# Twelve slots instead of eight for fetched expert rows, with loading semaphores merged

## Chip, cores and metric

The kernel runs on one core of one Trainium2 chip. The metric is the time of one execution in microseconds (us), the median of several runs; lower is better. The core has five engines with queues of their own: TensorE (PE, whose weight loads are listed as PEld), VectorE (DVE), ScalarE (ACT), GpSimd (POOL) and SyncE (SP, which here only issues DMAs).

## What is computed

A transformer block over x of 4 batches x 1024 positions x 128 features: a modulated layer norm, linear-attention-like heads with a decay mask, a gated output, and then a mixture of experts in which each of the 4096 tokens goes to its two best of eight experts. Cut to what matters here:

```python
logits = jnp.einsum('nd,ed->ne', xf, Wg)            # 4096 tokens, 8 experts
top_logits, top_idx = jax.lax.top_k(logits, 2)
top_w = jax.nn.softmax(top_logits, axis=-1)
h = jax.nn.gelu(jnp.einsum('nd,ehd->neh', xf, W1) + b1[None], approximate=False)
all_out = jnp.einsum('neh,edh->ned', h, W2) + b2[None]
selected = jnp.take_along_axis(all_out, top_idx[:, :, None], axis=1)
out = jnp.sum(selected * top_w[:, :, None], axis=1)
x = x + gb * out
```

## The kernel before, in words

The work is written out by hand, one instruction stream per engine, with semaphores between them. It has three parts.

Attention runs over 8 chunks x 4 batches (32 steps). While it runs, the tokens of finished chunks are routed: POOL sends each token's row, with its weight and its target row, to a buffer in HBM called `expert_in`, sorted by expert (indirect DMAs, L759).

The expert phase runs over 71 tiles of 128 rows. For tile t:

- SP fetches 128 rows of `expert_in` into slot t % 8 of the ring `xt`, which lies in the tile `state` (`fetch`, L428 to L433). It first waits until tile t - 8 has been scattered, since the scatter reads its row addresses out of the same slot.
- PE transposes the slot (`x_transpose`, L1712, three tiles ahead of the tile that it finishes), DVE copies the transpose out (L1335) and the expert's first weights in (L1329), PE does the first product (`up`, L1721, one tile ahead), ACT the gelu (L634), PE the second product (`down`, L1732).
- DVE adds the bias (L1342) and multiplies by the token's weight out of the slot (L1351), into slot t % 8 of the ring of results `ys`, which lies in `kp`. The bias add waits until tile t - 8 has been scattered.
- POOL scatters the result to `expert_out` in HBM (L823), with the row addresses in the slot of `xt`.

Per tile PE has the order x_transpose(t + 3), up(t + 1), down(t). The list of tiles comes in three parts: tiles 0 to 32, 33 to 40 and 41 to 70. SP waits for each part (`meta` 1, 2, 4), and for the sends that belong to it (`c_sc0` to `c_sc2`), before it fetches the part's first tile. During the expert phase the last two chunks are still being routed: DVE has their ranking and the lists, POOL their sends (at tiles 11 to 18 and 27 to 30), and ACT issues nine small DMAs that pad the regions (tiles 29 to 33, after `meta` 3). From tile 60 on ACT loads finished outputs back from `expert_out` (512 KB each), and from tile 62 on DVE adds them to x, one instruction per tile; the rest follows after the last tile, and SP writes the chunks out.

Semaphores of loads at the start and in attention: `w_mask` (the mask's half of the constants, L394), `w_out` (L396, waited for in `gates(1)`), `w_wo` (L395, waited for in `gates(0)`), `cb` (DVE's broadcast of the conditioning, L897, waited for by PE at L1477), `ww` and `wb` (the experts' weights and second bias, waited for before the expert phase).

Of the kernel before, what the change touches and what calls it, by code (L numbers as in the profile page):

```python
# [16 lines left out]
I32 = mybir.dt.int32  # L17
# [5 lines left out]
B, L, D = 4, 1024, 128  # L23
P = 128
NC = L // P
NT = B * NC
DE = 256
# [3 lines left out]
E, HID = 8, 512  # L31
# [11 lines left out]
FT = (2 * B * L + E * (P - 1)) // P  # L43
RING = 8
AFF = 8
KNOWN = 6
# [78 lines left out]
def build(nc, x, small, weights, rows, W_out, W1T, W2T, b2, wmod, consts, out):  # L125
    ctx = ExitStack()
    with ctx:
# [143 lines left out]
        def plan(width):  # L271
# [14 lines left out]

        xt = state[:, :, :, :].rearrange("p b h w -> p (b h w)")[:, 0:RING * XW].rearrange("p (u w) -> p u w", u=RING)
        ys = kp[:, :, :].rearrange("p b (u d) -> p (b u) d", d=D)
# [9 lines left out]

        names = ("w w_k w_c w_mod w_modr w_mask w_out w_wo x_in0 x_in1 x_in2 sigE sigR ce cr cb mp mc mcb mg fold bp bc1 half_ok g1 "
                 "a_st a_mv a_ve a_rs a_y a_m a_st2 a_mv2 a_ve2 a_rs2 a_z a_zT a_za "  # L300
                 "pqk pvp mx vv vp d e ep1 sp sum eps r rk k2 ka kb k1 kf kw tq tk qT qt qw kt sc pm fs o u dl st "
                 "oc g dn av gg tg gt y yc "
                 "b_out n_st n_mv n_ve n_mn n_rs n_yt n_xt n_x n_at n_zt n_pr n_af n_zT n_za "
                 "ww wb init c_r c_hT c_hs c_lg c_l c_m8 c_i8 c_if c_pk "
                 "c_us c_gap c_e2 c_w c_ps c_pl c_cnt c_di c_id c_sc0 c_sc1 c_sc2 "
                 "tile meta padd "
                 "f_xp f_xT f_ws f_m1 f_h f_m2 f_yb f_y o_v o_x "
                 + " ".join(f"f_xt{u} f_sc{u}" for u in range(RING)) + " " + " ".join(f"o_ld{c}" for c in range(KNOWN + len(LATE))))
        s = {n: sem("s_" + n) for n in names.split()}
# [74 lines left out]
        def _(sp):  # L384
# [8 lines left out]
            sp.dma_start(bqk[:, :], rows[:, 0:2 * DE]).then_inc(s["w_k"], 16)  # L393
            sp.dma_start(cst[:, C_MASK:], consts[:, C_MASK:]).then_inc(s["w_mask"], 16)  # L394
            sp.dma_start(wo_sb[:, :, :], W_out.rearrange("(h k) d -> k h d", h=2)).then_inc(s["w_wo"], 16)  # L395
            sp.dma_start(rowst[:, :], rows[:, 2 * DE:]).then_inc(s["w_out"], 16)  # L396
            for c in range(2, NC):
# [16 lines left out]
            def expert_weights(i):  # L414

                at = slice(i % E * HID, (i % E + 1) * HID)
                if i < 2 * E:
                    sp.dma_start((w1T, w2T)[i // E][:, at], (W1T, W2T)[i // E][:, at]).then_inc(s["ww"], 16)
                else:
                    sp.dma_start(b2_bc[:, :], b2.rearrange("e d -> (e d)").partition_broadcast(P)).then_inc(s["wb"], 16)  # L420

# [6 lines left out]
            def fetch(t):  # L428
                r = sp.value_load(meta_i[0:1, 0, t:t + 1], min_val=0, max_val=XROWS - P)
                u, turn = t % RING, t // RING  # L430

                until(sp, s[f"f_sc{u}"], 16 * turn)
                sp.dma_start(xt[:, u, :], X[bass.ds(r, P), :]).then_inc(s[f"f_xt{u}"], 16)  # L433
# [248 lines left out]
        def _(pool):  # L682
# [137 lines left out]
            def scatter(t):  # L820
                u = t % RING
                until(pool, s["f_y"], t + 1)
                pool.indirect_dma_start(  # L823
                    Y, bass.IndirectOffsetOnAxis(ap=xt[:, u, D + 1:D + 2].bitcast(I32), axis=0),
                    ys[:, u, :], None, bounds_check=2 * NT * P - 1, oob_is_err=False).then_inc(s[f"f_sc{u}"], 16)
# [23 lines left out]
        def _(dve):  # L849
# [46 lines left out]
            dve.wait_ge(s["cr"], 3)  # L896
            dve.tensor_copy(cB[:, :, :], bcast(cS[:, :], P)).then_inc(s["cb"], 1)  # L897
            first_norm(0, ya)
# [155 lines left out]
            def gates(n):  # L1054

                if n == 0:
                    dve.wait_ge(s["w_wo"], 16)
                    dve.tensor_scalar_mul(wo_sb[:, :, :], wo_sb[:, :, :], 0.5).then_inc(s["mg"], 1)
                    dve.wait_ge(s["mcb"], B)
                    gate_sizes(2, ya, sq, 1)  # L1060
                if n == 1:
                    dve.wait_ge(s["w_out"], 16)
                    for i, dst in enumerate((grow, move)):
# [273 lines left out]
            def gated(t):  # L1337
# [12 lines left out]
                until(dve, s["f_yb"], t + 1)  # L1350
                dve.tensor_scalar_mul(ys[:, u, :], ys[:, u, :], xt[:, u, D:D + 1]).then_inc(s["f_y"], 1)  # L1351

# [15 lines left out]
            for i, dst in enumerate((grow, move)):  # L1368
                dve.tensor_copy(dst[:, :, 2, :], mod[:, :, (1 - i) * D:(2 - i) * D]).then_inc(s["init"], 1)
            dve.wait_ge(s["x_in2"], 16 * (NC - AHEAD))  # L1370
            dve.wait_ge(s["w_mask"], 16)
            dve.wait_ge(s["init"], 2)
# [34 lines left out]

            dve.wait_ge(s["wb"], 16)
            dve.wait_ge(s["ww"], 32 * E)
            dve.wait_ge(s["pvp"], NT)  # L1410
# [64 lines left out]
        def _(pe):  # L1475

            pe.wait_ge(s["cb"], 1)  # L1477
            pe.wait_ge(s["w_mod"], 16)
# [229 lines left out]
            def x_transpose(t):  # L1708
                u = t % RING
                until(pe, s[f"f_xt{u}"], 16 * (t // RING) + 16)  # L1710
                until(pe, s["f_xT"], t - 1)
                pe.transpose((TA, TD)[u % 2][:, 0:P], xt[:, u, 0:D], ident).then_inc(s["f_xp"], 1)  # L1712

# [22 lines left out]
            pe.wait_ge(s["meta"], 1)  # L1736
            pe.wait_ge(s["ww"], 32 * E)
            for t in range(3):
# [68 lines left out]
```

## Time and profile before

| What | us |
|---|---|
| median of 3 runs | 525.2 |
| the three runs | 525.2, 526.31, 520.32 |
| the profiled execution, its own time | 526.89 |
| span of the profiled execution, first to last instruction | 525.1 |
| PE, PEld, DVE, ACT, POOL busy in the span | 454.4, 345.6, 400.6, 299.9, 354.2 |

The 525.1 us fall into attention (until about 337 us), the expert phase (from 337 to 512 us) and a tail (512 to 525 us). An engine's busy share is a mean over stages with different limits, so the rows further down are taken by stretch. An engine's idle time is put down to the event that ended it; a PEld wait is the wait of PE's queue, since the weight load comes first.

### The profile page before, as it was taken

Reading aid. Unit: us, or ns where it says so; the run is one execution under the profiler, and the core shown is the slowest. Engines: PE = TensorE matmul, PEld = TensorE weight load, DVE = VectorE, ACT = ScalarE, POOL = GpSimd, SP = SyncE. Lnnn points to the kernel's source line nnn. Section 1 sums busy time; section 2 is a strip of 40 time slices with the busy share of each in tenths; the row PEclk is TensorE's granted clock in tenths of the full one; section 3 lists DMA queues with packets and bytes.
Section 4 is the critical chain, followed back from the end, with each engine's and each line's share of the span. In section 5 each row is a group of like instructions: output and inputs, shape, how many; then the busy total and the mean of one; then the engine's idle time right before and its main releaser. Section 6 shows DMA issues by size and latency. Waiting matters only on the chain.

```text
span 525.1 us, 14870 instructions
## 1 busy us (share of the span) xinstructions
PE 454.4 (87%) x4187; PEld 345.6 (66%) x4187; DVE 400.6 (76%) x1369; ACT 299.9 (57%) x871; POOL 354.2 (67%) x494
## 2 busy tenths in 40 slices
PE   5769999999999999999999878699988778999880
PEld 4236656676666666566566545489978768998770
DVE  7889998878977878878878878747775665565577
ACT  1345667777677676667666546446555345565440
POOL 1235677768789889889888767747677475554450
PEclk9898999999999999999999999969999999999995
DMA  9300011111112112120010011112223232222836
GB/s 306 89 13 21 14 31 42 52 41 52 42 47 61 58 46 63 52 67 27 28 32 27 27 30 32 29 46 67 68 77 78 69 107 73 71 66 66 264 102 184
DMA packets 35663, 35.04 MB, mean 67 GB/s; under 512 B 6413, under 2 KB 29424, under 8 KB 35456
## 3 DMA queue, kind: packets, MB, share of 16 engines
q1 hardware_dynamic: 28096, 20.40, 14.4%
q0 software_dynamic: 4320, 8.47, 4.9%
q10 hardware_dynamic: 3168, 5.23, 3.1%
q8 instruction: 37, 0.61, 0.5%
q14 instruction: 42, 0.34, 0.2%
HBM read 18.72 MB, written 11.61 MB: 58 GB/s over the span
## 4 chain that ended last, share of the span: by engine, by line
PE 41%; DVE 17%; POOL 13%; issue 13%; DMA 8%; ACT 3%; ACTq 2%; DVEq 1%; SPq 0%; POOLq 0%
PE SS L1721 6%; POOL expert_in L759 4%; PE O L1578 4%; DMA expert_out<-kp,state 4%; PE M L1732 3%; PE O L1732 3%; PE M L1632 3%; PE PV L1533 3%; PE SX L1529 3%; DMA state<-expert_in 3%; PE M L1634 2%; POOL gg L779 2%; PE SX L1554 2%; PE TA L1604 2%; ACT nt L544 2%
## 5 line engine op out<-in xcount | busy, mean ns | idle before, releaser
L634 ACT ACTIVATE Pm<-SS,smallt 128x128 f32<-128x128 f32 x284 | 81.5, 368 | 76.0 <-PE SS L1721 64.0
L823 POOL DMA_INDIRECT expert_out<-kp,state x71 | 73.0, 1028 | 60.8 <-DVE kp L1351 50.0
L1721 PE MATMUL SS<-zT_all 128*128 128x128 f32 x568 | 76.5, 278 | 0.0
L1721 PEld LDWEIGHTS SS<-zT_all 128*128 128x128 f32 x568 | 70.4, 195 | 0.0
L1578 PE MATMUL O<-Pm,vs 128*17 128x128 f32 x1024 | 48.5, 281 | 1.5 <-DVE Pm L981 1.5
L981 DVE TENSOR_TENSOR Pm<-SX,cst 128x1024 f32<-128x1024 f32 x32 | 39.1, 1223 | 13.8 <-PE SS L1554 10.0
L701 POOL TENSOR_TENSOR k<-ex,rk 128x256 f32<-128x256 f32 x32 | 20.4, 639 | 35.2 <-DVE rk L948 33.7
L544 ACT ACTIVATE nt<-x_all,nshift,nrs 128x128 f32<-128x128 f32 x56 | 27.3, 488 | 28.1 <-POOL nshift L721 28.1
L1578 PEld LDWEIGHTS O<-Pm,vs 128*17 128x17 f32 x1024 | 19.5, 96 | 35.4 <-issue 33.2
L1732 PE MATMUL M<-w2T,Pm 128*128 x280 | 37.9, 278 | 4.4 <-ACT Pm L634 4.3
L1351 DVE TENSOR_SCALAR kp<-kp,state 128x128 f32<-128x128 f32 x71 | 22.0, 310 | 25.9 <-DVE kp L1342 24.0
L1732 PE MATMUL O<-w2T,Pm 128*128 x288 | 38.7, 277 | 2.9 <-ACT Pm L634 2.4
L1533 PE MATMUL PV<-wcat,zT_all 128*128 128x512 f32 x64 | 38.6, 687 | 1.8 <-DVE count L1143 1.8
L981 DVE TENSOR_TENSOR Pm<-SS,cst 128x1024 f32<-128x1024 f32 x32 | 38.9, 1217 | 0.0
L1554 PEld LDWEIGHTS SX<-qeo,kT 32*128 32x128 f32 x256 | 22.4, 189 | 24.8 <-issue 24.0
L759 POOL DMA_INDIRECT expert_in<-work,desti x32 | 32.9, 1027 | 7.3 <-issue 7.0
L1732 PEld LDWEIGHTS M<-w2T,Pm 128*128 128x128 f32 x280 | 34.0, 192 | 5.4 <-issue 5.1
L1732 PEld LDWEIGHTS O<-w2T,Pm 128*128 128x128 f32 x288 | 35.0, 192 | 3.8 <-issue 3.6
L759 POOL DMA_INDIRECT expert_in<-zT_all,desti x32 | 32.5, 1017 | 7.3 <-issue 6.8
L1554 PE MATMUL SX<-qeo,kT 32*128 32x256 f32 x256 | 36.9, 405 | 0.0
L1554 PE MATMUL SS<-qeo,kT 32*128 32x256 f32 x256 | 36.8, 405 | 0.0
L779 POOL TENSOR_TENSOR gg<-av,ps_ 128x256 f32<-128x256 f32 x32 | 24.8, 776 | 15.2 <-DVE av L968 14.5
(284 smaller groups left out, 1268.2 us busy)
## 6 DMA issues: line engine op xcount, KB each, us to landing
state<-expert_in SPq DMA_DIRECT2D x71, 65.0 KB
kp<-k SPq DMA_DIRECT2D x32, 112.0 KB, 2.1
x_all<-in_x_dram SPq DMA_DIRECT2D x8, 256.0 KB, 6.5
w1T<-in_W1T_dram SPq DMA_DIRECT2D x8, 256.0 KB, 3.0
w2T<-in_W2T_dram SPq DMA_DIRECT2D x8, 256.0 KB, 3.3
y_all<-expert_out ACTq DMA_DIRECT2D x4, 512.0 KB, 4.2
out_dram<-x_all SPq DMA_DIRECT2D x6, 256.0 KB
expert_out<-kp,state POOLq DMA_INDIRECT x71, 2.3
```

Of the source, the lines that this page charges most:

```text
L544: act.activation(nt[:, i, :], norm_input(i, m), ACT.Identity, bias=nshift[:, i:i + 1], scale=nrs[:, i:i + 1]).then_inc(s[f"n_{k}t"], 1)
L634: act.activation(hT[:, u % 2, k, :], S[u % 2][:, k * P:(k + 1) * P], ACT.Gelu, bias=smallt[:, bass.ds(e * 4 + k + SM_B1, 1)]).then_inc(s[" ...
L759: pool.indirect_dma_start(X, bass.IndirectOffsetOnAxis(ap=desti[:, at, choice, b:b + 1], axis=0), rows_at[at][:, b, choice, :], None).then ...
L779: pool.tensor_tensor(gg[:, :], av[:, :], ps_[:, b, :], ALU.mult).then_inc(s["gg"], 1)
L823: pool.indirect_dma_start(Y, bass.IndirectOffsetOnAxis(ap=xt[:, u, D + 1:D + 2].bitcast(I32), axis=0), ys[:, u, :], None, bounds_check=2 * ...
L981: dve.tensor_tensor(Pm[:, lo:lo + 8, :], (SX, SS)[pair][:, :].rearrange("p (h i) -> p h i", i=P), mask, ALU.mult).then_inc(s["pm"], 1)
L1351: dve.tensor_scalar_mul(ys[:, u, :], ys[:, u, :], xt[:, u, D:D + 1]).then_inc(s["f_y"], 1)
L1533: pe.matmul(PV[:, :], zT_all[:, n * P:(n + 1) * P], wcat[:, 512:], start=True, stop=True).then_inc(s["pvp"], 1)
L1554: ins = pe.matmul((PA, TD, S0, S1)[j][:, half_ * 256:(half_ + 1) * 256], kT[r:r + 32, half_, :], qeo[r:r + 32, b % 2, half_, :, :], start= ...
L1578: ins = pe.matmul(oj[32 * i:32 * i + VW, :], vs[:, b % 2, h, :], Pm[:, slot(h), :], start=False, stop=True, tile_position=(0, 32 * i), ski ...
L1721: ins = pe.matmul(S[u % 2][:, k * P:(k + 1) * P], w1s[:, u % 4, k * P:(k + 1) * P], xT[:, u % 4, :], start=True, stop=True)
L1732: ins = pe.matmul(y, hT[:, u % 2, k, :], w2T[:, bass.ds(e * HID + k * P, P)], start=k == 0, stop=k == 3)
```

## The change

The ring of fetched rows gets twelve slots (`AHEAD_ROWS`); it still lies in `state`. The ring of results keeps eight. The fetch of tile t now waits until tile t - 12 has been scattered, on the semaphore that belongs to that tile's slot of the results. Four loading semaphores go (`w_mask`, `w_out`, `cb`, `wb`): their loads count on `x_in2`, `w_wo`, `cr` and `ww`, and who waited for one of them waits for the sum. Four semaphores `f_xt8` to `f_xt11` come. Cut to its core:

```diff
+AHEAD_ROWS = RING + 4
-        xt = state[...][:, 0:RING * XW].rearrange("p (u w) -> p u w", u=RING)
+        xt = state[...][:, 0:AHEAD_ROWS * XW].rearrange("p (u w) -> p u w", u=AHEAD_ROWS)
-            sp.dma_start(cst[:, C_MASK:], consts[:, C_MASK:]).then_inc(s["w_mask"], 16)
+            sp.dma_start(cst[:, C_MASK:], consts[:, C_MASK:]).then_inc(s["x_in2"], 16)
-            sp.dma_start(rowst[:, :], rows[:, 2 * DE:]).then_inc(s["w_out"], 16)
+            sp.dma_start(rowst[:, :], rows[:, 2 * DE:]).then_inc(s["w_wo"], 16)
-                    sp.dma_start(b2_bc[:, :], ...).then_inc(s["wb"], 16)
+                    sp.dma_start(b2_bc[:, :], ...).then_inc(s["ww"], 16)
             def fetch(t):
                 r = sp.value_load(meta_i[0:1, 0, t:t + 1], min_val=0, max_val=XROWS - P)
-                u, turn = t % RING, t // RING
-                until(sp, s[f"f_sc{u}"], 16 * turn)
+                u = t % AHEAD_ROWS
+                done = t - AHEAD_ROWS
+                until(sp, s[f"f_sc{done % RING}"], 16 * (done // RING + 1))
                 sp.dma_start(xt[:, u, :], X[bass.ds(r, P), :]).then_inc(s[f"f_xt{u}"], 16)
-                    Y, bass.IndirectOffsetOnAxis(ap=xt[:, u, D + 1:D + 2].bitcast(I32), axis=0),
+                    Y, bass.IndirectOffsetOnAxis(ap=xt[:, t % AHEAD_ROWS, D + 1:D + 2].bitcast(I32), axis=0),
-            dve.tensor_copy(cB[:, :, :], bcast(cS[:, :], P)).then_inc(s["cb"], 1)
+            dve.tensor_copy(cB[:, :, :], bcast(cS[:, :], P)).then_inc(s["cr"], 1)
-                    dve.wait_ge(s["w_wo"], 16)
+                    dve.wait_ge(s["w_wo"], 32)
-                    dve.wait_ge(s["w_out"], 16)
-                dve.tensor_scalar_mul(ys[:, u, :], ys[:, u, :], xt[:, u, D:D + 1]).then_inc(s["f_y"], 1)
+                dve.tensor_scalar_mul(ys[:, u, :], ys[:, u, :], xt[:, t % AHEAD_ROWS, D:D + 1]).then_inc(s["f_y"], 1)
-            dve.wait_ge(s["x_in2"], 16 * (NC - AHEAD))
-            dve.wait_ge(s["w_mask"], 16)
+            dve.wait_ge(s["x_in2"], 16 * (NC - AHEAD) + 16)
-            dve.wait_ge(s["wb"], 16)
-            dve.wait_ge(s["ww"], 32 * E)
+            dve.wait_ge(s["ww"], 32 * E + 16)
-            pe.wait_ge(s["cb"], 1)
+            pe.wait_ge(s["cr"], 4)
                 u = t % RING
-                until(pe, s[f"f_xt{u}"], 16 * (t // RING) + 16)
+                until(pe, s[f"f_xt{t % AHEAD_ROWS}"], 16 * (t // AHEAD_ROWS) + 16)
-                pe.transpose((TA, TD)[u % 2][:, 0:P], xt[:, u, 0:D], ident).then_inc(s["f_xp"], 1)
+                pe.transpose((TA, TD)[u % 2][:, 0:P], xt[:, t % AHEAD_ROWS, 0:D], ident).then_inc(s["f_xp"], 1)
-            pe.wait_ge(s["ww"], 32 * E)
+            pe.wait_ge(s["ww"], 32 * E + 16)
```

## Rows read from the trace of the kernel before

**Rows 1.** Stretches: us, busy time (instructions) by engine, granted clock, DMA share, GB/s.
```profile
452.00:470.00 18.00, 18.00 (x163) 18.00 (x163) 10.85 (x38) 10.56 (x38) 9.23 (x10) 1.00 0.25 69
486.00:500.00 14.00, 11.53 (x98) 10.86 (x97) 8.27 (x26) 6.17 (x22) 6.50 (x6) 1.00 0.80 259
```
**Rows 2.** Waits of SP, whole span: who for whom, us in total, times, longest.
```profile
SPq L433 <- DMA expert_out<-kp,state: 86.0, 51, 9.7
```
**Rows 3.** Waits of PEld for fetched rows, 346 to 372 us.
```profile
PEld TA L1712 <- DMA state<-expert_in: 0.7, 2, 0.3
PEld SX L1712 <- DMA state<-expert_in: 0.6, 1, 0.6
```
**Rows 4.** The same, 372 to 394 us.
```profile
PEld SX L1712 <- DMA state<-expert_in: 1.4, 1, 1.4
PEld TA L1712 <- DMA state<-expert_in: 0.9, 1, 0.9
```
**Rows 5.** The same, 394 to 411 us.
```profile
PEld TA L1712 <- DMA state<-expert_in: 1.3, 2, 1.0
PEld SX L1712 <- DMA state<-expert_in: 1.2, 3, 0.6
```
**Rows 6.** The same, 433 to 486 us.
```profile
PEld SX L1712 <- DMA state<-expert_in: 3.4, 2, 1.9
```
**Rows 7.** The same, 486 to 512 us.
```profile
PEld TA L1712 <- DMA state<-expert_in: 2.3, 3, 1.2
PEld SX L1712 <- DMA state<-expert_in: 1.3, 1, 1.3
```
**Rows 8.** Chain that ended last, from 346 us on: start, us, what.
```profile
346.43 1.73 PE SS L1721 x8
...
432.93 3.22 DMA expert_out<-kp,state
...
436.31 1.85 DMA state<-expert_in
...
474.40 0.90 PE SS L1721 x8
...
485.75 4.75 DMA expert_out<-kp,state
...
490.67 3.79 DMA state<-expert_in
```
**Rows 9.** Timeline of POOL: start, us, what [idle before, what ended it].
```profile
417.49 0.98 POOL L823 DMA_INDIRECT expert_out<-kp,state  x1 [2.64 <-DVE kp L1351]
...
431.61 1.02 POOL L759 DMA_INDIRECT expert_in<-zT_all,desti  x1 [0.30 <-DVE kp L1351]
```
**Rows 10.** Timeline of DVE: bias adds of tiles 8 and 9.
```profile
369.96 0.29 DVE L1342 TENSOR_TENSOR kp<-O,b_bc 128x128 f32<-128x128 f32 x1 [0.38 <-issue]
...
372.26 0.29 DVE L1342 TENSOR_TENSOR kp<-M,b_bc 128x128 f32<-128x128 f32 x1 [0.49 <-PE M L1732]
```
**Rows 11.** All waits of DVE from 372.6 to 394 us.
```profile
DVE kp L1351 <- DVE kp L1342: 3.1, 8, 0.5
```
**Rows 12.** The longest of DVE's waits, 394 to 411 us.
```profile
DVE kp L1342 <- PE M L1732: 3.1, 3, 1.3
```
**Rows 13.** The longest of PE's waits, 411 to 433 us.
```profile
PE M L1732 <- ACT Pm L634: 4.3, 3, 3.0
```
**Rows 14.** Timeline of PE: transposes of tiles 41 and 51.
```profile
442.22 0.27 PE L1712 MATMUL SX<-cst,state 128*128 128x128 f32 x1
...
461.18 0.27 PE L1712 MATMUL SX<-cst,state 128*128 128x128 f32 x1
```
**Rows 15.** Timeline of DVE: bias adds of tiles 65 and 66.
```profile
500.91 0.28 DVE L1342 TENSOR_TENSOR kp<-M,b_bc 128x128 f32<-128x128 f32 x1
...
502.87 0.28 DVE L1342 TENSOR_TENSOR kp<-O,b_bc 128x128 f32<-128x128 f32 x1
```
**Rows 16.** The first instruction that waits on a merged semaphore of loads (DVE, `gates(0)`).
```profile
L1058 DVE TENSOR_SCALAR wo_sb<-wo_sb x1: 510/510/510, 40.2 to 40.2; 128x256 f32<-128x256 f32 x1
```

More of the change, by code:

```diff
@@ L285, in build @@
         pad_i = cB[0:1, 3, 0:E + 1].bitcast(I32)
-        xt = state[:, :, :, :].rearrange("p b h w -> p (b h w)")[:, 0:RING * XW].rearrange("p (u w) -> p u w", u=RING)
+        xt = state[:, :, :, :].rearrange("p b h w -> p (b h w)")[:, 0:AHEAD_ROWS * XW].rearrange("p (u w) -> p u w", u=AHEAD_ROWS)
         ys = kp[:, :, :].rearrange("p b (u d) -> p (b u) d", d=D)
@@ L297, in build @@
         S = (S0, S1)
-        names = ("w w_k w_c w_mod w_modr w_mask w_out w_wo x_in0 x_in1 x_in2 sigE sigR ce cr cb mp mc mcb mg fold bp bc1 half_ok g1 "
+        names = ("w w_k w_c w_mod w_modr w_wo x_in0 x_in1 x_in2 sigE sigR ce cr mp mc mcb mg fold bp bc1 half_ok g1 "
                  "a_st a_mv a_ve a_rs a_y a_m a_st2 a_mv2 a_ve2 a_rs2 a_z a_zT a_za "
@@ L303, in build @@
                  "b_out n_st n_mv n_ve n_mn n_rs n_yt n_xt n_x n_at n_zt n_pr n_af n_zT n_za "
-                 "ww wb init c_r c_hT c_hs c_lg c_l c_m8 c_i8 c_if c_pk "
+                 "ww init c_r c_hT c_hs c_lg c_l c_m8 c_i8 c_if c_pk "
                  "c_us c_gap c_e2 c_w c_ps c_pl c_cnt c_di c_id c_sc0 c_sc1 c_sc2 "
@@ L307, in build @@
                  "f_xp f_xT f_ws f_m1 f_h f_m2 f_yb f_y o_v o_x "
-                 + " ".join(f"f_xt{u} f_sc{u}" for u in range(RING)) + " " + " ".join(f"o_ld{c}" for c in range(KNOWN + len(LATE))))
+                 + " ".join(f"f_xt{u}" for u in range(AHEAD_ROWS)) + " " + " ".join(f"f_sc{u}" for u in range(RING)) + " " + " ".join(f"o_ld{c}" for c in range(KNOWN + len(LATE))))
         s = {n: sem("s_" + n) for n in names.split()}
@@ L419, in expert_weights @@
                 else:
-                    sp.dma_start(b2_bc[:, :], b2.rearrange("e d -> (e d)").partition_broadcast(P)).then_inc(s["wb"], 16)
+                    sp.dma_start(b2_bc[:, :], b2.rearrange("e d -> (e d)").partition_broadcast(P)).then_inc(s["ww"], 16)
             for c in range(1, NC):
```

## The prediction

> **What bounds the kernel now.** The change sits in the expert phase, so I read that phase alone, from 337 to 512 us, in this order: busy time by stretch, SP's waits, PE's waits for fetched rows by stretch, the chain that ended last, and then DVE and POOL around the places where PE waited.
>
> In an undisturbed part of the phase PE has no gap: 18.00 us busy in 18.00 [rows 1]. Ten tiles, from the transpose of 41 to that of 51, take 442.22 to 461.18, which is 18.96 us or 1.90 us a tile [rows 14]. That is PE's own pace.
>
> SP waits 51 times, 86.0 us in all, for a scatter to land before it may fetch again [rows 2]. These waits cost nothing by themselves, since SP has nothing else to do. The cost appears where the rows come too late for PE. The chain shows one such loop. The scatter of tile 31 starts at 432.93 and needs 3.22 us to land; then the fetch of tile 39 into the same slot needs 1.85 us from 436.31 [rows 8]; only then can PE transpose tile 39. The loop from the scatter of tile t - 8 to the transpose of tile t is too long when the scatter is late (POOL has sends to issue in between) or when landings are slow: 4.75 and 3.79 us in the loop at 485.75 [rows 8].
>
> PE's queue waits for fetched rows 16 times: 0.7 + 0.6 us in 346 to 372 [rows 3], 1.4 + 0.9 in 372 to 394 [rows 4], 1.3 + 1.2 in 394 to 411 [rows 5], 3.4 in 433 to 486 [rows 6], 2.3 + 1.3 in 486 to 512 [rows 7]. That is 1.3 + 2.3 + 2.5 + 3.4 + 3.6 = 13.1 us. It is the most that this ring can give back if each wait goes and nothing takes its place.
>
> **The change part by part.**
>
> *Twelve slots.* The count of fetches, their size and SP's instructions for each stay. Only the wait moves, from the scatter of tile t - 8 to that of t - 12, four tiles earlier. At PE's own pace that is 4 x 1.90 = 7.6 us [rows 14], while the longest single wait for rows is 1.9 us [rows 6]. For tile 39 the scatter to wait for would be that of tile 27, which starts at 417.49 [rows 9]; with the slowest landing shown, 4.75 us [rows 8], the slot is free at 422.2, about 14 us before the 436.31 at which the fetch now starts [rows 8]. So a fetch should no longer be late by its slot, anywhere.
>
> A fetch can still be held by its list. Tile 41 is the first of the last list and needs the last sends to `expert_in`. The last one starts at 431.61 and takes 1.02 us [rows 9]. No landing of a send stands in these rows; the nearest is the scatter's 3.22 us [rows 8], which puts it at 434.8 to 435.9. With 1.85 us for the fetch its rows are there at about 437.7 or earlier, if nothing shifts. PE wants them at 442.22 now, and about 5.3 us earlier after the change (the sum below), at 436.9. But the sends move too, by the 3.4 us that are won before 411 us, so the rows are there at about 434.3, 2.6 us ahead of the need. If the sends did not move, tile 41 would be late by up to 0.8 us. I take nothing and keep 0.8 as a bound.
>
> How much of each stretch reaches the end:
>
> - 346 to 372, waits 1.3 us. DVE is nearly as loaded as PE here: it waits 0.38 us before the bias add of tile 8 and 0.49 before that of tile 9 [rows 10], and then for no other engine until 394 [rows 11]. An earlier PE can advance DVE by no more than 0.38 + 0.49 = 0.87 us, less than 1.3. I take 0.9.
> - 372 to 394, waits 2.3 us. Over these 21 us DVE only waits for itself (the multiply behind its own bias add, 3.1 us in 8 [rows 11]): it also computes the second list and ranks tokens, and sets the pace. PE's waits for rows lie behind it. I take 0; the other end is 2.3.
> - 394 to 411, waits 2.5 us. DVE is ahead now: it waits 3.1 us in three bias adds for one bank of PE alone [rows 12], more than the 2.5. I take all 2.5.
> - 411 to 433, no wait for rows. PE waits for ACT, 4.3 us in three [rows 13], which waits for the last list from DVE to pad the regions. That list follows DVE's tiles, so this stretch neither gives nor takes; it is shifted as a whole by the 0.9 + 2.5 = 3.4 us won so far.
> - 433 to 486, waits 3.4 us (tiles 39 and 57). PE is the bound [rows 1]: all 3.4, in sum 6.8 by here, of which 5.3 (3.4 + 1.9) before tile 41.
> - 486 to 512, waits 3.6 us. DVE has one addition of finished outputs per tile from tile 62 on. Where it sets the pace, the bias adds of tiles 65 and 66 stand 502.87 - 500.91 = 1.96 us apart [rows 15], 0.06 over PE's 1.90. For the six tiles 62 to 67, until DVE no longer stages tiles, that costs 6 x 0.06 = 0.4 us. I take 3.6 - 0.4 = 3.2.
>
> What follows tile 70 (its scatter, the last loads, the last additions and stores) hangs on it and moves with it.
>
> *Merged semaphores.* No load is moved on its queue. DVE's first wait on a merged semaphore stands before an instruction at 40.2 us, and the loads it waits for are among SP's first eight [rows 16]; the load that now counts with the first (`rowst`) is issued directly behind it. The mask stands ahead of the chunks of x in the same queue, and one instruction waits for both as before; PE's wait on `cr` is for the same DVE instruction. The second bias and the experts' weights are loaded during attention. Cost 0; the cover is everything ahead of 40.2 us, and if it were gone, one load would be waited for. Three wait instructions fewer gain nothing that can be seen.
>
> *Twelve slots in `state`.* The slots reach further into the attention's state, but SP waits for the last read of all of `state` before the first fetch, as before. Four more fetches go out at the start of the phase; PE needs them only at tile 8, so they are covered by eight tiles of PE's work.
>
> The sum: 0.9 + 0 + 2.5 + 3.4 + 3.2 = 10.0 us. Against the profiled execution's own time, 526.89, it gives 516.9. The median of the runs shown is 525.2, 1.7 us below it, and one run is at 520.32, so the waits differ from execution to execution. I set the sum against the median: **525.2 - 10.0 = 515.2 us**.
>
> **The rivals.**
>
> 1. *All waits go.* If DVE's work between 346 and 394 gives way as PE comes earlier, all 13.1 us come back: 512.1. For it: every wait that PE ends costs it a restart beside the wait itself. Against: DVE has no gap there [rows 11].
> 2. *The lists keep the time.* If what sets the end of the middle (411 to 433) is not moved by an earlier PE, the gains before it vanish in PE's waits for ACT [rows 13]: 3.4 + 3.2 = 6.6 us, 518.6. Against: DVE's waits for PE up to 411 [rows 12] say that the list, which is computed by DVE, was behind PE.
> 3. *The end gives nothing.* From 486 to 500 the DMA engines are 0.80 busy with 259 GB/s [rows 1], since six outputs of 512 KB are loaded back. If late landings and not the slots set the pace there (DVE's additions waiting for the outputs), 3.2 us fall away: 518.4. Against: with twelve slots the fetches for that stretch are issued ahead of it. The Trainium skill has a rule for this rival (DMA: Bandwidth & Descriptors, "Issuing engines are not separate DMA queues"): transfers started by the scalar, sync and gpsimd engines run on the same 16 DMA engines and interleave. By that rule a fetch issued earlier only trades places with other transfers, and the crowded stretch stays crowded; the trace agrees so far that a fetch there takes 3.79 instead of 1.85 us [rows 8].
> 4. *No change.* If the fetch was late for another reason than its slot, as SP's own pace or the lists, 525.2. Against: the chain goes scatter, fetch, PE at each long wait [rows 8].
> 5. *Slower, by the clock.* Without pauses PE could be granted the lower clock for longer. Where the phase begins, at 346.43, eight matmuls of `up` took 1.73 us instead of the 0.90 later [rows 8], about the ratio of the chip's two levels, 1.2 and 2.4 GHz; with `down` as much, a tile would lose 1.66 us. Six more such tiles eat up the 10.0 us; twelve would give 525.2 + 10 = 535. Against: 18 us of PE without a gap ran at a granted 1.00 [rows 1].
>
> **How the numbers follow.** The sum above 0.56; all waits 0.14; lists 0.10; the end 0.08; no change 0.08; slower 0.04. About 1% (5 us) is what a measurement can tell from no change here, so faster means below 520: the first four cases make 0.88, of which I move 0.04 to "same" because 518.6 and 518.4 lie near the bound and the runs before spread over 6 us. Faster 0.84, same 0.12, slower 0.04. The likeliest case has its own range of 513 to 517.5: 2.3 us more if the stretch 372 to 394 gives way, and less by 0.8 for tile 41 and by about 1.5 for the spread between the profiled execution and the median. The whole range goes from 511 (all waits, and a us for restarts) to 519.5 (lists or end), which leaves out the last two cases.
>
> **What would show it.** SP's waits for the scatter should shrink, PE's waits for fetched rows should go from 16 to almost none, and the chain should hold no piece of scatter and fetch before the last tile. Between 372 and 394 DVE should still have no gap; between 394 and 411 its waits for PE should shrink; the stretch of tiles 62 to 67 should run at about 1.96 us a tile. The forecast is wrong if PE waits as long for something else (DVE's bias add, ACT), if tile 41 waits for its list, or if the granted clock falls in the phase.

## The result and the profile after

The changed kernel takes 507.7 us (median of 4 runs, 507.01 to 508.38). The kernel before, run beside it on the same chip, takes 525.75 us (4 runs, 520.32 to 535.71). The ratio is 0.971, 95% interval 0.9658 to 0.9762; it leaves out the run of 535.71 us, a slow one, without which the median of the kernel before is 525.2 us. The profiled execution took 507.53 us, its span is 505.6 us (525.1 before).

The waits that the change aims at are gone. SP's waits for scatters fell from 86.0 us in 51 [rows 2] to this (us in total, times, longest; whole span):

```profile
SPq L435 <- DMA expert_out<-kp,state: 50.1, 36, 3.1
```

PE's queue waited for rows 16 times before [rows 3 to 7]. In the whole expert phase after, 337 to 500 us, one wait is left, that of tile 2, whose fetch waits for no slot:

```profile
PEld TA L1711 <- DMA state<-expert_in: 1.0, 1, 1.0
```

The chain that ended last (shares of the span by engine, from the page) holds 55% PE where it held 41%, and 2% DMA where it held 8%:

```profile
span 505.6 us, 14869 instructions
...
PE 55%; DVE 16%; POOL 12%; issue 9%; ACT 3%; DMA 2%; ACTq 2%; DVEq 1%; SPq 1%; POOLq 0%
```

In order of time the same chain no longer alternates scatter, fetch and PE [rows 8]. From about 421 us on it stays on PE, down-products 1.89 us apart, in the crowded stretch too, until the last tile's scatter (start, us, what):

```profile
466.04 0.89 PE M L1731 x8
467.93 0.89 PE O L1731 x8
...
479.31 0.89 PE O L1731 x8
...
481.20 0.89 PE M L1731 x8
...
492.81 2.42 DMA expert_out<-kp,state
```

The stretches that answer to [rows 1] show it as well (same columns). PE had 11.53 us of work in the 14 us of the crowded stretch before; now it has no gap, although the DMA engines are about as busy as they were, 0.84:

```profile
435.00:455.00 20.00, 20.00 (x182) 20.00 (x181) 12.10 (x44) 11.73 (x42) 9.68 (x11) 1.00 0.25 69
470.00:484.00 14.00, 14.00 (x128) 14.00 (x127) 11.30 (x35) 8.85 (x31) 7.79 (x7) 1.00 0.84 281
```

To see where the time came from, I cut the expert phase at the same work in both traces: the start of the first up-product of tile 0 (346.2 us before, 340.4 after), DVE's bias adds of tiles 9, 19, 25, 35 and 60, and the start of the down-products of tile 70 (509.4 and 490.0). Four of the bias adds in DVE's timeline of before (that of tile 9 is in [rows 10]):

```profile
394.58 0.29 DVE L1342 TENSOR_TENSOR kp<-M,b_bc 128x128 f32<-128x128 f32 x1 [0.51 <-PE M L1732]
...
409.99 0.29 DVE L1342 TENSOR_TENSOR kp<-M,b_bc 128x128 f32<-128x128 f32 x1 [1.30 <-PE M L1732]
...
436.59 0.29 DVE L1342 TENSOR_TENSOR kp<-M,b_bc 128x128 f32<-128x128 f32 x1 [0.37 <-PE M L1732]
...
487.82 0.29 DVE L1342 TENSOR_TENSOR kp<-O,b_bc 128x128 f32<-128x128 f32 x1
```

And all five in DVE's timeline of after:

```profile
363.75 0.29 DVE L1343 TENSOR_TENSOR kp<-M,b_bc 128x128 f32<-128x128 f32 x1
...
386.04 0.29 DVE L1343 TENSOR_TENSOR kp<-M,b_bc 128x128 f32<-128x128 f32 x1 [0.25 <-PE M L1731]
...
398.65 0.29 DVE L1343 TENSOR_TENSOR kp<-M,b_bc 128x128 f32<-128x128 f32 x1 [0.27 <-PE M L1731]
...
425.37 0.29 DVE L1343 TENSOR_TENSOR kp<-M,b_bc 128x128 f32<-128x128 f32 x1 [0.41 <-PE M L1731]
...
472.76 0.29 DVE L1343 TENSOR_TENSOR kp<-O,b_bc 128x128 f32<-128x128 f32 x1
```

The differences between neighbours give the length of each stretch; the stretches carry the numbers 1 to 6 below.

| stretch (times of before) | before, us | after, us | won | predicted |
|---|---|---|---|---|
| 1: start to tile 9 (346-372) | 26.0 | 23.4 | 2.7 | 0.9 |
| 2: tiles 10-19 (372-394) | 22.3 | 22.3 | 0.0 | 0 |
| 3: tiles 20-25 (394-411) | 15.4 | 12.6 | 2.8 | 2.5 |
| 4: tiles 26-35 (411-433 and a tile) | 26.6 | 26.7 | -0.1 | 0 |
| 5: tiles 36-60 (433-486) | 51.2 | 47.4 | 3.8 | 3.4 |
| 6: tile 61 to the end (486-512) | 21.6 | 17.2 | 4.4 | 3.2 |
| the phase | 163.2 | 149.6 | 13.6 | 10.0 |
| phase starts earlier | 346.2 | 340.4 | 5.8 | 0 |

(Won is rounded from unrounded ends.) With an unchanged tail, 15.6 us, this is the whole difference of the spans, 19.5 us. Two things need an experiment: that the earlier fetch is what wins the 13.6 us, and whether the 5.8 us belong to the change.

### The profile page after: what moved, and what is told of

It reads as the page before. It is cut to its first block, busy times and chain, and to the rows that moved or that the text cites. A ratio compares the mean times of both kernels' runs of the same rounds, so it can differ in the third digit from the quotient of the medians.

```text
span 505.6 us, 14869 instructions
## 1 busy us (share of the span) xinstructions
PE 449.2 (89%) x4187; PEld 344.1 (68%) x4187; DVE 397.0 (79%) x1369; ACT 299.7 (59%) x871; POOL 354.4 (70%) x494
## 4 chain that ended last, share of the span: by engine, by line
PE 55%; DVE 16%; POOL 12%; issue 9%; ACT 3%; DMA 2%; ACTq 2%; DVEq 1%; SPq 1%; POOLq 0%
PE SS L1720 10%; PE O L1731 5%; PE M L1731 5%; PE O L1577 5%; POOL expert_in L761 4%; PE PV L1532 3%; PE SX L1528 3%; PE SX L1553 3%; PE M L1631 3%; PE M L1633 3%; PE TA L1603 2%; PE O L1565 2%; POOL gg L781 2%; DVE Pm L983 2%; POOL k L703 2%
## 5 line engine op out<-in xcount | busy, mean ns | idle before, releaser
L825 POOL DMA_INDIRECT expert_out<-kp,state x71 | 73.3, 1033 | 46.8 <-DVE kp L1352 35.5
L1352 DVE TENSOR_SCALAR kp<-kp,state 128x128 f32<-128x128 f32 x71 | 22.3, 314 | 24.1 <-DVE kp L1343 21.8
L1532 PE MATMUL PV<-wcat,zT_all 128*128 128x512 f32 x64 | 37.4, 667 | 1.8 <-DVE count L1144 1.8
L1553 PEld LDWEIGHTS SX<-qeo,kT 32*128 32x128 f32 x256 | 22.3, 188 | 24.1 <-issue 23.3
L1528 PE MATMUL SX<-wcat,zT_all 128*128 128x512 f32 x64 | 33.9, 612 | 1.2 <-DVE wcat L930 1.2
```

Source lines behind the costliest of these rows:

```text
L825: pool.indirect_dma_start(Y, bass.IndirectOffsetOnAxis(ap=xt[:, t % AHEAD_ROWS, D + 1:D + 2].bitcast(I32), axis=0), ys[:, u, :], None, bou ...
L1528: pe.matmul(PA[:, :], zT_all[:, n * P:(n + 1) * P], wcat[:, 0:512], start=True, stop=True).then_inc(s["pqk"], 1)
L1532: pe.matmul(PV[:, :], zT_all[:, n * P:(n + 1) * P], wcat[:, 512:], start=True, stop=True).then_inc(s["pvp"], 1)
L1553: ins = pe.matmul((PA, TD, S0, S1)[j][:, half_ * 256:(half_ + 1) * 256], kT[r:r + 32, half_, :], qeo[r:r + 32, b % 2, half_, :, :], start= ...
```

## The experiments

Each is the changed kernel with the edit shown, unless said otherwise. The profiled execution of the ten slots took 519.58 us, the longest of its six, and its phase began late, so there I read only the phase.

**The kernel before again, and the change without its core.** Three kernels, timed beside 25 runs of the kernel before (median 522.35 us): that kernel itself, the merged semaphores with eight slots, and the twelve slots with the old wait.

> The unchanged kernel, profiled a second time. In the first profile the expert phase took 163.2 us from the first product of tile 0 (346.2) to the last second product (509.4), and it began 5.8 us later than in the changed kernel (340.4), because one DVE addition of the attention (kf, step 29) took 3.0 us at 304.7 instead of about 0.4, after a late landing of kp. Theory R (the ring gives back only the waits for rows, and the 5.8 us are a stall that comes and goes from execution to execution): ratio 1.00 to the kernel before; the phase again 161 to 165 us; the stall at step 29 may be missing, and then the phase begins at about 341. Theory M (the 5.8 us belong to the program as it is laid out): the stall is there again, at the same step, and the phase begins at 345 to 347.

```diff
-AHEAD_ROWS = RING + 4
+AHEAD_ROWS = RING
```

> The changed kernel with twelve slots set back to eight, so the merged semaphores alone. Theory R: same time as before, ratio 0.995 to 1.005, PE's waits for rows 11 to 15 us as before. Theory M (the merges shift the program and thereby remove the stall at the end of attention): 5 to 6 us faster, ratio about 0.99, the phase begins at about 340 and still lasts about 163 us.

```diff
-                done = t - AHEAD_ROWS
+                done = t - RING
```

> The changed kernel, twelve slots and all, but the fetch of tile t still waits for the scatter of tile t - 8. If it is the earlier fetch that gives the gain of the phase (theory R), this is as slow as the merges alone, within 2 us, with 11 to 15 us of waits of PE for rows. A rival, that the further slots help by their place in memory or by the semaphores, would give the time of the changed kernel, about 508 us.

| | median us (n) | ratio to before, 95% |
|---|---|---|
| before again | 523.68 (10) | 1.0003 [0.9955, 1.0052] |
| merged semaphores alone | 524.37 (10) | 1.0004 [0.9961, 1.0048] |
| twelve slots, old wait | 522.8 (10) | 1.0015 [0.9979, 1.0052] |

All three are the kernel before, to half a per cent. The merges cost nothing and win nothing, and four more slots in memory win nothing as long as the fetch waits for the scatter of tile t - 8. The earlier wait is the whole gain. PE's waits for rows are there in each (337 to 512 us: us in total, times, longest). The kernel before again:

```profile
PEld SX L1712 <- DMA state<-expert_in: 10.5, 7, 2.7
PEld TA L1712 <- DMA state<-expert_in: 5.0, 5, 1.8
```

The merges alone:

```profile
PEld SX L1711 <- DMA state<-expert_in: 9.9, 7, 2.2
PEld TA L1711 <- DMA state<-expert_in: 3.6, 5, 2.3
```

Twelve slots with the old wait:

```profile
PEld SX L1711 <- DMA state<-expert_in: 8.0, 6, 3.1
PEld TA L1711 <- DMA state<-expert_in: 6.2, 7, 2.5
```

These are 15.5, 13.5 and 14.2 us. In the first and the third, 0.8 and 1.0 of it is tile 2's, whose fetch waits for no slot; the second, like the first profile, puts that tile's wait down to no DMA. Without it they are 14.7, 13.5 and 13.1, where the first profile had 13.1. The sum is alike, but single waits are longer, up to 3.1 us where the first profile had none over 1.9 [rows 6], and the phases take 165.3, 166.5 and 167.2 us where it had 163.2. The waits alone don't make that difference; what does is seen in the runs with the old wait in one part of the phase, below.

All three begin the phase at 340.2 to 341.5 us, as the changed kernel does. So the start at 346.2 belongs to that one execution and not to eight slots.

**Ten slots.**

```diff
-AHEAD_ROWS = RING + 4
+AHEAD_ROWS = RING + 2
```

> Ten slots: each fetch may start two tiles (3.8 us) earlier instead of four (7.6 us). The longest single wait for rows was 1.9 us, so theory R expects nearly all of the gain already: 507 to 510 us, PE's waits for rows under 1 us. If the four tiles are needed (landings slower in some executions than in the profile), the time lies halfway, about 512 to 516 us.

511.19 us (6 runs, 509.49 to 519.58), ratio 0.9717 [0.9644, 0.9789]. Two slots win most of it. Stretches 2 to 5 are as long as with twelve slots (22.3, 12.6, 26.6, 47.4 us). Only the crowded end is longer, 19.2 against 17.2 us, and there one wait of PE's queue for rows is left, that of tile 68 (337 to 505 us):

```profile
PEld TA L1711 <- DMA state<-expert_in: 1.7, 1, 1.7
```

So two tiles more room are enough in the quiet stretches, and too few where the outputs are loaded back; one tile more was not tried. In this execution the phase began late as well, at 348.8 us, and stretch 1 took 25.0 us with no wait after tile 2: 1.6 us over the 23.4 of the changed kernel. The start of the phase shows where they went (columns as in [rows 1]). With ten slots:

```profile
348.80:352.80 4.00, 4.00 (x20) 4.00 (x20) 1.91 (x5) 1.14 (x4) 1.83 (x2) 0.50 0.29 69
```

In the kernel before, which began at 346.2 us:

```profile
346.20:349.90 3.70, 3.70 (x19) 3.70 (x19) 1.93 (x6) 1.14 (x4) 1.84 (x2) 0.50 0.13 38
```

In the changed kernel:

```profile
340.40:344.40 4.00, 4.00 (x35) 3.82 (x35) 2.08 (x6) 2.50 (x9) 1.83 (x2) 1.00 0.33 87
```

The two late phases begin with PE's clock granted at 0.50, the lower of its two levels (1.2 instead of 2.4 GHz), and PE gets through little more than half of the matmuls. Below I use the 1.6 us as the price of a late start; in the first profile they are part of the 2.7 us won in stretch 1, and no work of the ring.

**The old wait in one part of the phase.** Three kernels with twelve slots in which some tiles wait for the scatter of t - 8 and all others for that of t - 12. The first of them:

```diff
-                done = t - AHEAD_ROWS
+                done = t - (RING if 8 <= t < 33 else AHEAD_ROWS)
```

> Twelve slots; only tiles 8 to 32 wait for the scatter of tile t - 8 again. The forecast's terms for these stretches were 0.9 + 0 + 2.5 = 3.4 us of the gain (theory W, waits as read in the first profile, with DVE hiding those from 372 to 394): 511 to 512 us. Profiles of three eight-slot runs without the stall in attention put 5 to 7 us there against the changed kernel (theory C: in most executions the waits are longer, and a longer wait is followed by a stretch of the granted clock at its lower level): 513 to 515 us.

The second has `33 <= t < 57` in this place.

> Twelve slots; only tiles 33 to 56 wait for the scatter of tile t - 8 again, where the one long wait is tile 39's, 2.0 to 2.8 us in four profiles. Theory W: its price is that wait, 2 to 2.8 us: about 510 us. Theory C: after it the granted clock falls for some 3.4 us at about tile 40, as it did near 434 us in the three eight-slot runs of the last set, and the price is 3.5 to 4.5 us: 511 to 512.5 us.

The third has `57 <= t < 71`.

> Twelve slots; only tiles 57 to 70 wait for the scatter of tile t - 8 again. Theory W, the forecast's terms: 1.5 (tile 57) + 3.2 = 4.7 us: about 512.5 us. Theory C: 5.5 to 7 us, since the profiles show 4.4 to 5.5 us in the last stretch and about 1.5 at tile 57: 513 to 515 us. The three losses (this, tiles 8 to 32, tiles 33 to 56) should add up to the 15 us between eight and twelve slots, within 2 us, if each wait costs by itself.

| old wait for tiles | median us (n) | ratio, 95% | phase us | against 149.6 |
|---|---|---|---|---|
| 8 to 32 | 514.96 (4) | 0.9786 [0.9703, 0.9869] | 156.3 | +6.7: stretch 1 +3.7, 2 +0.4, 3 +2.4 |
| 33 to 56 | 513.53 (4) | 0.9782 [0.968, 0.9884] | 152.2 | +2.6: stretch 5 +2.3 |
| 57 to 70 | 515.69 (4) | 0.9831 [0.9752, 0.991] | 157.8 | +8.2: stretch 4 +0.6, 5 +1.5, 6 +6.1 |

One execution of the second took 1480.58 us; its cause is unknown, and the median of the other three is 512.04 us. The kernel before had 523.92 us beside these (6 runs). In the phase the three prices add up to 17.5 us, and the three profiles above with the old wait in every tile are 15.7 to 17.6 us longer than the changed kernel: as far as one profile of each can show, the parts neither overlap nor make up for each other. Each is paid mostly where its tiles are. The medians, with three or four runs each, can't tell the three apart.

The price of a part can be more than its waits. Tiles 57 to 70 have these waits (337 to 505 us):

```profile
PEld SX L1711 <- DMA state<-expert_in: 3.6, 3, 1.8
PEld TA L1711 <- DMA state<-expert_in: 2.1, 1, 2.1
```

That is 5.7 us, of which 4.4 lie in stretch 6, which grew by 6.1. The two windows around its longest wait (columns as in [rows 1]), that of tile 64, show the rest:

```profile
473.40:476.80 3.40, 1.44 (x13) 1.33 (x12) 1.59 (x5) 0.51 (x2) 1.96 (x2) 0.99 0.87 318
476.80:480.20 3.40, 3.22 (x16) 2.92 (x15) 1.30 (x5) 1.14 (x4) 0.00 (x0) 0.51 0.71 210
```

PE is busy for 1.44 of 3.40 us, and in the next 3.40 us its clock is granted at 0.51, the lower level. Half of the pace for 3.40 us is 1.7 us, and 4.4 + 1.7 = 6.1. The lower clock stands after tile 12's wait of 2.6 us as well, with the old wait in tiles 8 to 32. There the waits of stretch 1 (2.9 us) and 1.7 us would make 4.6, and the stretch grew by 3.7: not all of it reached the end. The waits of PE's queue for rows:

```profile
PEld TA L1711 <- DMA state<-expert_in: 2.9, 2, 2.6
PEld SX L1711 <- DMA state<-expert_in: 2.8, 2, 2.0
```

And the two windows around tile 12's:

```profile
362.80:366.20 3.40, 0.96 (x9) 0.86 (x9) 1.62 (x8) 0.47 (x2) 2.49 (x5) 1.00 0.31 83
366.20:369.60 3.40, 3.40 (x19) 3.40 (x18) 0.68 (x4) 1.90 (x6) 1.02 (x1) 0.50 0.21 58
```

It does not follow each such wait. With the old wait in tiles 33 to 56, tile 39 waits 2.1 us and the clock stays at 1.00, and stretch 5 grows by 2.3 us, little more than the wait. The wait:

```profile
PEld SX L1711 <- DMA state<-expert_in: 2.1, 1, 2.1
```

The windows around it:

```profile
427.00:430.00 3.00, 1.59 (x13) 1.58 (x14) 1.11 (x3) 0.21 (x1) 1.90 (x2) 1.00 0.38 102
430.00:433.50 3.50, 3.50 (x34) 3.50 (x33) 1.56 (x6) 2.07 (x8) 0.98 (x1) 1.00 0.24 64
```

The kernel before again shows the lower clock as well, behind tile 39's wait of 2.7 us:

```profile
434.20:437.60 3.40, 3.40 (x18) 3.40 (x18) 0.29 (x1) 1.14 (x4) 0.21 (x1) 0.50 0.31 78
```

The merges alone have two such stretches behind waits, and the twelve slots with the old wait two, besides one at the phase's start. The first profile shows the lower clock inside the phase only up to 349.9 us, the late start, behind no wait for rows. Less that start's 1.6 us its phase is 161.6 us, and the three others are 3.7, 4.9 and 5.6 us longer. At 1.7 us for each stretch at the lower clock, and with the 1.6, 0.4 and 0.0 us by which their waits are longer, 3.3, 3.8 and 5.1 of these are accounted for.

**Eight slots without the crowd.** The kernel before, with the loads of finished outputs and their additions held back until the last tile:

```diff
-                if t == FT6 + 5:
-                    for u in range(RING):
-                        act.wait_ge(s[f"f_sc{u}"], 16 * len(range(u, FT6, RING)))
-                if FT6 + 5 <= t < FT6 + 5 + KNOWN:
-                    c = t - FT6 - 5
-                    act.dma_start(outputs(c), ...).then_inc(s[f"o_ld{c}"], 16)
                 expert(t)
             for u in range(RING):
                 act.wait_ge(s[f"f_sc{u}"], 16 * len(range(u, FT, RING)))
+            for c in range(KNOWN):
+                act.dma_start(outputs(c), ...).then_inc(s[f"o_ld{c}"], 16)
...
-                if FT6 + 7 <= t < FT6 + 16:
-                    i = t - FT6 - 7
-                    combine(i // 3, i % 3)
                 gated(t)
-            for c in range(3, KNOWN):
+            for c in range(KNOWN):
```

> The kernel before (eight slots) with the loads of finished outputs and their additions held back until after the last tile, so that the end of the expert phase has the DMA engines for itself; the whole is slower for it, by some 5 to 12 us, and only the stretch from tile 60 to 70 is read: 21.6 to 22.7 us with eight slots, 17.2 with twelve. If the waits there come of the crowded DMA engines alone, it falls to 17 to 18 us; if the eight slots are short by themselves, as at tiles 12, 39 and 57, it stays at 20 us or more.

527.84 us in one run, since its tail takes 28.6 instead of 15.6 us; the phase is what it was made for. No tile after 39 waits for rows, and stretch 6 takes 17.2 us with eight slots, as with twelve. The windows (columns as above) show the DMA engines at 0.23 where they were at 0.80 [rows 1], and PE without a gap:

```profile
455.00:470.00 15.00, 15.00 (x135) 14.92 (x134) 9.42 (x33) 8.80 (x32) 7.83 (x8) 1.00 0.25 68
470.00:484.00 14.00, 14.00 (x128) 14.00 (x127) 8.36 (x31) 8.71 (x32) 6.87 (x8) 1.00 0.23 64
```

The edit takes DVE's additions out of the stretch too, but in the kernel before the first of them starts at 492.6 us, behind the waits of tiles 64 and 65 (they end at 488.7 and 492.0), and did not make these. So the crowd is what makes eight slots too few at the end: it lengthens the loop of scatter and fetch [rows 8]. Either cure works there, a quiet memory or a fetch four tiles earlier, and the earlier fetch costs no time that these runs show. Tile 57's wait is gone in this execution as well, although in the kernel before it ended at 474.1 us, 10 us ahead of the first load (483.8): the edit does not explain that, and what makes this tile late stays open.

**What bounds it next.** Stretch 4 is unchanged, 26.7 us, and PE still waits there for ACT, which issues nine pad transfers ahead of its activations (395 to 430 us; before: [rows 13]):

```profile
PE M L1731 <- ACT Pm L636: 3.4, 2, 3.1
PE O L1731 <- ACT Pm L636: 0.8, 1, 0.8
```

So I had SP issue the pads, behind the fetch of tile 40:

```diff
             for t in range(FT1, FT12):
                 fetch(t)
+            sp.wait_ge(s["init"], 10)
+            sp.wait_ge(s["meta"], 3)
+            for e in range(E + 1):
+                r = sp.value_load(pad_i[0:1, e:e + 1], min_val=0, max_val=XROWS - P)
+                sp.dma_start(X[bass.ds(r, P), :], pad[:, :]).then_inc(s["padd"], 16)
...
-                if 29 <= t <= 33:
-                    for e in range(2 * t - 58, min(2 * t - 56, E + 1)):
-                        pad_region(e)
```

> Twelve slots, and the nine DMAs that pad the regions are issued by SP, after the fetch of tile 40, instead of by ACT at tiles 29 to 33. With twelve slots SP has issued tile 40 at 412.8 us and then idles until 424, so the pads (about 1.1 us each) fit in. PE's wait for ACT between tiles 29 and 33 was 6.4 us in two banks. If ACT's issuing sets that stretch: 3 to 6 us faster than twelve slots alone, 502 to 505 us. If DVE's list sets it (DVE had no gap there): 507 to 508 us. If tile 41 now waits for the pads: slower than 508 us.

505.6 us (4 runs), 0.9627 [0.9555, 0.9698]. PE's waits for ACT are gone and stretch 4 takes 23.3 instead of 26.7 us, but stretch 5 takes 49.3 instead of 47.4. The 3.4 us won made the last list late: tile 41 waits for its rows (PEld, 337 to 505 us):

```profile
PEld SX L1706 <- DMA state<-expert_in: 2.4, 1, 2.4
```

SP, ahead of the fetch of tile 41, waits for the last pad (398 to 436 us):

```profile
SPq L456 <- DMA expert_in<-wmod_sb: 1.4, 1, 1.4
```

That is the wait for tile 41's list that the prediction bounded for the change itself; it came with this edit. The next kernel issues the pads behind the fetch of tile 37, three fetches earlier, and POOL's last eight sends four each behind the scatters of tiles 27 and 28 instead of two each behind 27 to 30:

```diff
-                if 27 <= t < 27 + B:
-                    send(NC - 1, 2 * t - 54)
-                    send(NC - 1, 2 * t - 53)
+                if 27 <= t < 29:
+                    for i in range(4):
+                        send(NC - 1, 4 * (t - 27) + i)
```

> Twelve slots; the pads are issued by SP after the fetch of tile 37 (instead of 40), and POOL puts the last eight sends behind the scatters of tiles 27 and 28, four each, instead of two each behind 27 to 30. With the pads on SP alone the stretch from tile 25 to 35 fell from 26.7 to 23.3 us, but tile 41 then waited 2.4 us for its list's rows, as the last send ended at 423.8 and the last pad was issued at 425. If both end some 3 us earlier, tile 41 no longer waits: 2 to 3 us faster than with the pads alone, 502 to 505 us. If the bunched sends hold up the scatters and with them the results' ring, no faster than 505.6.

It was timed in five rounds beside the changed kernel itself.

> The changed kernel again, beside the kernel before in five rounds, to have the gain with a tighter interval. With the waits of the eight-slot profiles (13 to 15 us without tile 2's) and what follows them, 14 to 16 us: ratio 0.969 to 0.974. With the forecast's sum, 10 us: 0.981.

| | median us (n) | ratio to before, 95% |
|---|---|---|
| before | 521.74 (11) | |
| the change | 507.97 (6) | 0.975 [0.9709, 0.9791] |
| with pads on SP and earlier sends | 504.15 (5) | 0.9663 [0.9627, 0.9699] |

The intervals of the two do not meet: this version beats both kernels. It was not timed beside the pads on SP alone. Its stretches 4 and 5 take 23.4 and 46.8 us, no wait of PE's queue for rows is left, and in the place of the waits for ACT stand these (395 to 430 us):

```profile
PE M L1728 <- DVE kp L1340: 0.4, 1, 0.4
PE O L1728 <- DVE kp L1340: 0.2, 1, 0.2
```

Sixteen slots were not tried.

## Why the prediction was right or wrong

The direction and the mechanism were right: the fetch was late by its slot, and four tiles of lead remove each wait that eight slots made. The size was wrong, in the terms of stretches 1 and 6 and in the price of a wait. 10.0 us were forecast where the first two profiles show 13.6 in the phase, and the median came out at 507.7, not 515.2.

*Step by step.*

- Stretch 2, "I take 0": shown, 22.3 us in both. Of the waits of 2.3 us there nothing reached the end. It is not so in every execution: the twelve slots with the old wait took 23.9 us here, with a wait of 1.6 at tile 22, and 14.0 in stretch 3.
- Stretch 3, 2.5: measured 2.8 between the profiles, and 2.4 with the old wait in tiles 8 to 32.
- Stretch 4, 0: measured -0.1. It was shifted as a whole, as forecast, and tile 41's list was not late.
- Stretch 5, 3.4: measured 3.8. The parts alone give 2.3 and 1.5, in sum 3.8.
- The merges and the place in `state`, 0: shown (ratios 1.0004 and 1.0015).
- Stretch 1, 0.9: mis-sized. Between the profiles it is 2.7, of which 1.6 are the price of that execution's late start, paid at the lower clock (ten slots, above); the 1.1 that remain are near the 0.9. But in the part alone it is 3.7 us, with a wait of 2.63 at tile 12 and the lower clock behind it. The bound of 0.87 us came from the 0.38 + 0.49 us by which DVE waited in one execution [rows 10], the first of which the profile puts down to no engine (issue); where a wait is longer than that, it moves DVE too, and the bound is no bound.
- Stretch 6, 3.6 - 0.4 = 3.2: mis-sized twice. The subtraction was wrong: PE sets the pace there, down-products 1.89 us apart and not 1.96, and DVE keeps up. And the waits are larger elsewhere than in the profile I read: 4.4 us were won between the profiles, and 6.1 is the price alone.

*The step that weighed most* was to price the waits by one execution, at their own length, and to subtract that from the median. The same eight slots make tile 12 wait 0.34 us in one profile and 1.8 in another, tile 65 1.33 and 2.27; and a long wait can be followed by 3.4 us at the lower clock, 1.7 us that the profile I read shows behind none. It had the shortest phase of the four profiles in which every tile has the old wait and the loads stand where they were, although 1.6 us of it were its late start. That start, 5.8 us ahead of the phase, hid this, for it made 526.89 us look like the median. The shortfall adds up: 515.2 - 507.7 = 7.5 us, which is 3.6 of the phase (13.6 - 10.0) and 5.8 of the start, less the 1.7 by which 525.2 lies under 526.89, less the 0.2 by which the changed kernel's profiled execution lies under its median. An execution with the old wait that starts in time is 15.7 to 17.6 us longer in the phase; by medians the change is worth 13.8 us (521.74 to 507.97) to 17.5 (525.2 to 507.7).

*The rivals.* "All waits go" was nearest, 13.1 us for the waits; its reason was not, since the stretch 372 to 394 gave nothing. That a wait can cost more than itself, which stood there as a restart, is shown, through the clock, behind seven of fourteen long waits (last section). "The lists keep the time" fell: stretch 4 moved with the rest. "The end gives nothing" fell: with twelve slots and a DMA share of 0.84 PE has no gap. The rule named for it (the Trainium skill, DMA: Bandwidth & Descriptors, "Issuing engines are not separate DMA queues"), that transfers of all issuing engines interleave on the same 16 DMA engines, agrees with the runs: with the loads held back, eight slots are enough in that stretch. It makes the loop longer, but a loop with enough lead is not waited for. "Slower, by the clock" went the other way. The 1.73 us at 346.43 that it was worked out from are the lower clock at the late start of that one execution (0.50 up to 349.9 us), not a mark of PE working without pauses. Later in the phase it came behind waits that eight slots cause, and the change takes these away. After, the lower clock shows inside the phase only from 407.4 to 414.2 us, where PE waits for ACT in any case and the stretch kept its length.

## What to carry to other kernels

A ring is too short when the consumer's queue waits for its rows while the fetch waits for the slot; a small addition (here two slots to eight) can bring most of the gain, and the last of it comes where other transfers crowd the same memory, so size the lead by the slowest landing there. Read such waits from more than one execution before they become terms of a sum, for they jitter (tile 12's from 0.34 to 1.8 us) while the time without them hardly does (stretch 6 takes 17.2 us wherever no tile in it waits). And compare traces by stretches cut at the same work, not by the span: a late start of one execution looks like a gain of the change.

## What the runs showed of the hardware

**One DVE addition took 3.0 us instead of 0.4.** The late start of the phase goes back to attention, at 304.7 us. Before (timeline: start, us, instruction), one addition of two tiles in SBUF, held up a little by a late load, begins 0.07 us behind the first of four POOL instructions that stand back to back, and ends 0.3 us behind the last of them:

```profile
304.67 0.74 POOL L779 TENSOR_TENSOR gg<-av,ps_ 128x256 f32<-128x256 f32 x1
...
304.74 3.00 DVE L959 TENSOR_TENSOR kf<-k,kp 128x256 f32<-128x256 f32 x1 [0.61 <-DMA kp<-k]
...
305.36 0.73 POOL L734 TENSOR_TENSOR np<-nt,grow 128x256 f32<-128x256 f32 x1
306.04 0.73 POOL L709 TENSOR_TENSOR ps_<-ps_,ep 128x256 f32<-128x256 f32 x1
306.73 0.72 POOL L747 TENSOR_TENSOR y_all<-np,move 128x256 f32<-128x256 f32 x1
```

The next addition of this kind starts 5.0 us later than in the trace of after (319.2 against 314.2 us). The hold-up itself is 3.2 us of this; most of the rest came while PE's clock was granted at 0.50, from 312.4 to 315.8 us. It is not carried unchanged to the 5.8 us: both traces have further stretches at the lower clock on the way, before from 339.7 us on, after from 325.5 to 332.4. After, the same addition is through before POOL's first:

```profile
304.09 0.41 DVE L961 TENSOR_TENSOR kf<-k,kp 128x256 f32<-128x256 f32 x1
...
304.72 0.74 POOL L781 TENSOR_TENSOR gg<-av,ps_ 128x256 f32<-128x256 f32 x1
```

In the execution with ten slots it was held up again, and the phase began late again:

```profile
304.84 3.28 DVE L961 TENSOR_TENSOR kf<-k,kp 128x256 f32<-128x256 f32 x1 [0.33 <-DMA kp<-k]
...
305.05 0.74 POOL L781 TENSOR_TENSOR gg<-av,ps_ 128x256 f32<-128x256 f32 x1
```

In the other ten profiled executions this addition took about 0.4 us and the phase began between 339.1 and 342.4 us. A rule of the Trainium skill bears on it (SBUF — State Buffer, "Who interferes with whom"): a DVE instruction with two inputs in SBUF contends with a GpSimd instruction that reads SBUF, and the order of issue decides which of them blocks. The two traces agree with the first half; with the second only the kernel before does, for with ten slots the addition starts 0.21 us ahead of POOL's first instruction by the profile, and is held up all the same. No run here moved one of the two on purpose, so this cause is argued, not shown.

**The lower clock came after some waits of PE and not after others.** Of the fourteen waits for rows of over 2 us in these profiles, seven were followed by 3.4 us at the lower level (2.06, 2.15, 2.20, 2.63, 2.71, 2.82 and 3.06 us) and seven were not (2.04, 2.05, 2.11, 2.26, 2.27, 2.43 and 2.55 us). What decides it stays open.
